# Two instruction queues reordered in the odd steps of a fused two-layer graph network: VectorE adds h after two splits, GpSimd takes roots first

## The edit

In odd steps VectorE takes `split_h` and `split_xc` ahead of the two `add_h` operations, which now stand just before `split_nmp`. In odd steps GpSimd takes `root_x` ahead of `bias_x` and `split_sums`. Operations, sizes and the order of even steps stay the same.

```diff
@@ VectorE, step(h, d) @@
                 if q == 1 and exists(n):
                     join(h - 1, n, 1)
-                if q == 1 and exists(h):
-                    if exists(n):
-                        dve.wait_ge(cr_ready, n + 1)
-                    add_h(h, d, 0)
-                    add_h(h, d, 1)
                 if q == 0 and exists(n):
                     add_shared(h)
                     join(h, n, 0)
                 if exists(h + 1):
                     split_h(h + 1, (d + 1) % 4)
                 if exists(n):
                     split_xc(n)
+                if q == 1 and exists(h):
+                    if exists(n):
+                        dve.wait_ge(cr_ready, n + 1)
+                    add_h(h, d, 0)
+                    add_h(h, d, 1)
                 if exists(h):
                     split_nmp(h, q)
@@ GpSimd, step(h, d) @@
                 if exists(h + 1):
                     root_x1(h + 1)
+                if q == 1 and exists(h + 2):
+                    root_x(h + 2, q)
                 if exists(h + 2):
                     bias_x(h + 2, q)
                 if q == 1 and exists(h):
                     split_sums(h, q)
-                if exists(h + 2):
+                if q == 0 and exists(h + 2):
                     root_x(h + 2, q)
                 if q == 0 and exists(h):
                     split_sums(h, q)
```

## The computation

```python
# layer 0
d = adj.sum(axis=1) ** (-0.5)
x = x + einsum(d[:, :, None] * adj * d[:, None, :], h @ weight) + bias
# layer 1, on the new h = relu(layernorm(x)); xc is h transposed
c = relu(bn(conv1d(xc, conv1_w, 0)))
x_conv = relu(bn(conv1d(c, conv2_w, 8)) + xc)          # 17 taps
s = h @ w_se.T + b_se
A = exp(-squared_distances(s))                         # the kernel also masks it with adj
x_nmp = A * adj @ relu(h @ w_msg.T + b_msg)
gi = concat(x_conv, x_nmp) @ w_ih.T + b_ih ; gh = h @ w_hh.T + b_hh
r = sigmoid(gi_r + gh_r) ; z = sigmoid(gi_z + gh_z)
x = x + (1 - z) * tanh(gi_n + r * gh_n) + z * h
```

## Baseline

| what | us |
|---|---|
| time, median of 3 runs | 386.84 (384.94 to 387.23) |
| profiled execution: its time, its span | 386.16, 384.4 |
| busy: PE (TensorE) | 363.0 (94%) |
| busy: DVE (VectorE) | 295.5 (77%) |
| busy: ACT (ScalarE) | 258.1 (67%) |
| busy: POOL (GpSimd) | 170.6 (44%) |
| chain that ended last, by engine | PE 66%, DVE 18%, issue 5%, ACT 4%, POOL 3%, DMA 2% |

### Its profile

The page is one execution under the profiler, slowest core; times in us unless marked ns, Lnnn a source line. Parts: engine busy times, 40 slices in busy tenths (PEclk is TensorE's granted clock), DMA queues, the critical chain, the costliest instruction groups (busy, mean ns, idle before and its releaser), DMA issues.

```text
span 384.4 us, 6984 instructions
## 1 busy us (share of the span) xinstructions
PE 363.0 (94%) x2301; PEld 328.2 (85%) x2301; DVE 295.5 (77%) x782; ACT 258.1 (67%) x578; POOL 170.6 (44%) x190
## 2 busy tenths in 40 slices
PE   5858999999999999999999999999999999999997
PEld 5647889897998979898898979898898979888986
DVE  5697888589795879589795879589795879466675
ACT  4678986768596766858597766867687666562342
POOL 3774877346251826337161825437162734131000
PEclk9878999999999999999999999999999999999999
DMA  7612002030030303011030303021030000000001
GB/s 284 199 58 84 0 3 84 0 107 5 13 99 0 111 0 113 1 68 43 0 109 0 109 0 109 0 61 48 2 110 0 29 3 28 2 28 2 27 2 55
DMA packets 9963, 19.16 MB, mean 50 GB/s; under 512 B 1104, under 2 KB 1616, under 8 KB 9808
## 3 DMA queue, kind: packets, MB, share of 16 engines
q1 hardware_dynamic: 9648, 18.36, 14.2%
q10 hardware_dynamic: 288, 0.47, 0.4%
HBM read 14.62 MB, written 4.19 MB: 49 GB/s over the span
## 4 chain that ended last, share of the span: by engine, by line
PE 66%; DVE 18%; issue 5%; ACT 4%; POOL 3%; DMA 2%; SPq 0%; DVEq 0%; ACTq 0%; POOLq 0%
PE psum L430 16%; PE psum L330 8%; PE psum L331 8%; PE psum L332 8%; PE psum L343 7%; PE psum L465 5%; PE psum L377 4%; DVE stretch_b L1036 3%; PE psum L402 3%; DVE kern L1016 3%; POOL rstd L1268 2%; PE psum L353 2%; DVE RES L926 2%; DMA X<-in_x 2%; DVE stats L894 2%
## 5 line engine op out<-in xcount | busy, mean ns | idle before, releaser
L1297 POOL TENSOR_TENSOR c_lo<-c,c_hi 128x512 fp32r<-128x512 f32 x16 | 26.1, 1634 | 98.3 <-DVE k_node L966 98.3
L1253 POOL TENSOR_TENSOR roots<-powers,minus_half 128x8 f32<-128x8 f32 x16 | 30.5, 1907 | 28.1 <-ACT adjT L659 13.7
L1016 DVE TENSOR_TENSOR kern<-kern,adjT 128x512 f32<-128x512 f32 x32 | 37.1, 1200 | 7.3 <-POOL shift L1270 4.2
L1025 DVE TENSOR_TENSOR nmp_lo<-psum,nmp_hi 128x512 fp32r<-128x512 f32 x16 | 11.1, 691 | 38.6 <-ACT nmp_hi L740 38.5
L1305 POOL TENSOR_TENSOR sums_lo<-sums,sums_hi 128x650 fp32r<-128x650 f32 x16 | 26.3, 1645 | 26.0 <-ACT sums_hi L690 26.0
L343 PE MATMUL psum<-adjT,h 128*128 128x256 f32 x128 | 33.6, 409 | 3.7 <-ACT h L665 3.7
L330 PE MATMUL psum<-hT_hi,w_hi 128*128 128x512 f32 (+1 forms) x65 | 28.9, 445 | 4.5 <-DVE hT_lo L933 4.5
L665 ACT ACTIVATE h<-X,shift,scale 128x128 f32<-128x128 f32 x64 | 26.6, 482 | 7.9 <-POOL shift L1259 7.9
L716 ACT ACTIVATE kL<-psum 32x256 fp32r<-32x256 f32 x32 | 12.0, 375 | 29.0 <-PE psum L445 28.6
L343 PEld LDWEIGHTS psum<-adjT,h 128*128 128x128 f32 x128 | 25.2, 208 | 7.2 <-ACT adjT L659 3.9
L465 PE MATMUL psum<-kern,msg 128*128 128x256 f32 x128 | 30.3, 379 | 0.0
(11 more groups left out here) (161 smaller groups left out, 1072.4 us busy)
## 6 DMA issues: line engine op xcount, KB each, us to landing
ADJ<-in_adj SPq DMA_DIRECT2D x32, 256.0 KB, 3.3
X<-in_x SPq DMA_DIRECT2D x15, 256.0 KB, 3.6
out_y<-stretch_a SPq DMA_DIRECT2D x15, 256.0 KB, 2.1
stretch_a<-in_taps SPq DMA_DIRECT2D x1, 1088.0 KB, 7.5
gates_f<-in_gates SPq DMA_DIRECT2D x1, 576.0 KB, 5.0
X<-in_x ACTq DMA_DIRECT2D x1, 256.0 KB, 2.8
out_y<-stretch_a SPq DMA_DIRECT2D x2, 128.0 KB, 1.8
small<-in_small ACTq DMA_DIRECT2D x1, 200.5 KB, 4.2
```

What stands on the lines that cost most here:

```text
L1016: dve.tensor_tensor(edges[:, b], kern[:, b], adjT[d][:, b], ALU.mult).then_inc(edges_ready, 1)
L1253: pool.tensor_tensor(roots0[q][:], powers0[:], minus_half[:], ALU.pow).then_inc(roots0_ready, 1)
L1297: pool.tensor_tensor(c1_lo[:, :, 2 * q:2 * q + 2, 2:2 + QPH], c1[q][:, :, C1PAD:C1PAD + N].rearrange("p b (j f) -> p f b j", f=4), c1_hi[: ...
```

## A guess before measuring

The prediction took TensorE to bound the changed steps: 4.5 us of waits plus 1.6 us of restarts gave 6.1 us, less about 1 us for contention; 386.84 - 5.1 gave 381.7 us, range 380.0 to 384.8.

## On the chip

Faster: a run takes 1.6% less time than it did.

The kernel after took 380.57 us, median of 6 runs (379.01 to 381.02), against 386.92 us (384.94 to 387.42) for the kernel before beside it. The ratio is 0.9838, with a 95% interval of 0.981 to 0.9865: about 6.35 us less. The profiled execution took 380.06 us, and its span is 378.2 us instead of 384.4 us.

The account below looks back on a forecast made before the run.

Parts of the forecast that it names:

- where TensorE waits, and what the wait is worth: Gate product in six odd steps: TensorE waits for hT_lo, 4.5 us, plus 1.6 us of restarts; 6.1 us could go.
- `add_h` fits into the idle time behind the splits: VectorE, odd steps: add_h moves behind both splits, where VectorE waits 1.84 us for nmp_hi before nmp_lo.
- The outcome that the prediction feared: Odd steps: add_h slowed to twice 2.19 us delays nmp_lo and gates; TensorE waits about 0.9 us each, about 387 us.
- `add_h` alone sets the wait: VectorE, odd steps: only add_h's 2.19 us ahead of hT_lo makes TensorE wait; moved, hT_lo is ready about 2 us earlier.
- GpSimd's part needs no price of its own: Odd-step mask, 3.54 us against 1.75 in the even step: running it without GpSimd beside frees VectorE earlier, with no separate gain.
- about 1 us taken off for contention: GpSimd's displaced operations beside hT_lo, xc_lo and add_h may slow them; about 1 us subtracted from the gain.

## Looking back

### Why the prediction was right, and which steps of it were not

**Main cause.** The kernel became 6.35 us faster (386.92 to 380.57 us) because VectorE no longer delivers the low part of the normalized input, `hT_lo`, too late in six odd steps. Before, TensorE stood 4.5 us in total, about 0.75 us a time, ahead of the gate product that needs it; after, that wait is gone, and an odd step lasts 21.08 instead of 22.09 us. Two things made it late, and removing either is enough: `add_h`, the two operations that stood just ahead of it, and the mask, VectorE's product of the kernel matrix with `adjT`, which ran slowed beside GpSimd. That the moment of `hT_lo` decides is shown both ways: with GpSimd's order changed and 2.29 us of useless VectorE work put before `hT_lo`, the wait came back (4.6 us in 6 times) and the time was 386.52 us; with the same useless work in the full change, where VectorE has idle time, it was 380.86 us.

**Right: where TensorE waits, and what the wait is worth.** The prediction took 4.5 us of waits and 6 x 0.27 us of restarts, since the first matmul after a wait showed 0.50 us in the chain where its neighbours show 0.23. After, that matmul shows 0.23 us as well. The sum of both, 6.1 us, is what the six odd steps lost together (6.13 us).

**Right: `add_h` fits into the idle time behind the splits.** Its two operations took 2.19 us in the new place as in the old, and `nmp_lo` after it still waits 1.09 us for its own input. The outcome that the prediction feared, `add_h` slowed to twice its length and delaying the gates, didn't come.

**Wrong: that `add_h` alone sets the wait, and that GpSimd's part needs no price of its own.** The prediction reasoned that the mask, faster without GpSimd beside it, would only free VectorE earlier, since TensorE doesn't wait for the mask. But `hT_lo` stood behind two delays of the same size on VectorE: `add_h`, 2.19 us, and the odd step's mask, 3.54 us beside GpSimd and 1.29 us without it. `hT_lo` was only about 0.75 us late, so taking away either is enough. VectorE's reorder alone took 380.56 us and GpSimd's alone 380.85 us, each without the wait; together they gave 380.57 us. VectorE takes its queue in order, so what slowed the mask also delayed what stood behind it, up to VectorE's next wait. The chain of the kernel before already shows this: from the mask's second half to `hT_lo` VectorE doesn't wait for another engine (start, us, what).

```profile
219.37 1.96 DVE kern L1016
...
221.95 1.09 DVE stretch_b L1062
223.07 2.19 DVE stretch_b L1036 x2
225.26 0.61 DVE hT_lo L933
```

The forecast for the full change came out well although its cause was only half of the story: the two gains are one gain, so leaving one of them out cost nothing. That was luck. A forecast for GpSimd's part alone, no gain, would have missed all of it.

**Mis-sized: about 1 us taken off for contention.** GpSimd's displaced operations were to slow `hT_lo`, `xc_lo` and `add_h`. These took 0.69, 0.68 and 2.19 us in the full change, all within 0.01 us of before, so that term measured zero, and it makes up most of the difference between the predicted 381.7 and the measured 380.57 us. Nor did such slowing cost time where it came: with GpSimd's order changed alone `xc_lo` took about 1.7 us in four of the six odd steps, and the kernel still took 380.85 us.

**The mechanism on VectorE and GpSimd.** In the kernel before, `bias_x` ran from 217.60 to 218.89 us and `split_sums` from 218.85 to 220.77 us, and the mask's two multiplications lay across them: the first started at 217.78 us and took 1.66 us, the second at 219.37 us and took 1.96 us. With GpSimd's order changed alone, so that neither ran beside the mask, each took 0.69 us. So both operations held the mask up. `add_h` ran beside the same `bias_x` in the kernel after and kept its 2.19 us; it takes one input from PSUM, and the mask takes both from SBUF. The Trainium skill, page SBUF — State Buffer, section Who interferes with whom, says that a VectorE instruction with two SBUF inputs contends with a GpSimd instruction that reads SBUF, and one with at most one SBUF input doesn't (outside the two-port modes). The Trainium skill, page SBUF — State Buffer, section SBUF: two separate sides, says that whichever of the two starts first gets the shared port pair for the whole instruction. The traces agree with both, with the numbers just given: each multiplication started while a GpSimd operation ran, and ended after it. That a port is the reason is the page's account; the runs show only which operations slow each other.

### What to carry to other kernels

Where a critical engine waits for one result, list everything that its producer runs between its own last wait for another engine and that result, and compare each item with how late the result is: here 0.75 us of lateness stood against two items of about 2.2 us, so either was worth the whole gain and both together no more. An operation that is much longer in one place than in another (3.54 against 1.75 us) is a candidate for that list even if nobody waits for its own output. Put work whose consumer is far off, such as `add_h`, behind the result that is waited for, into the idle time that the view of waits shows on the same engine.

### What the runs showed of the hardware that was not expected

The order of two starts at most about 0.1 us apart decides which engine is slowed. In the full change `xc_lo` (both inputs in SBUF) started at 220.33 us and GpSimd's `bias_x` at 220.38: `xc_lo` took its usual 0.68 us and `bias_x` 1.77 us. With GpSimd's order changed alone `bias_x` started first in four of the six odd steps, in one of them at 221.23 us against 221.34: it took 1.27 us, and `xc_lo` 1.71 us. In the other two steps of that run `xc_lo` was ahead by 0.01 and 0.02 us, and it took 0.68 us and `bias_x` 1.80 us. The Trainium skill, page SBUF — State Buffer, section Who interferes with whom, says that issue order, not the shape of the operations, decides who blocks; these pairs agree.

Busy time counts the time in which an operation is held up by another engine: VectorE's fell from 295.5 to 283.2 us for the same 782 instructions. Less of it is no gain by itself. With VectorE's reorder alone its busy time stayed at 295.1 us, and the kernel was as fast (380.56 us).
